# A recommender tower on one core: ScalarE copies all of tile 0's transposes, the last table's rows are placed tile by tile, and tile 1's first transposes stand ahead of a wait

## The chip, the cores and the metric

The kernel runs on one core of a Trainium2 chip. TensorE multiplies matrices into PSUM (and transposes), VectorE and ScalarE work element by element and copy PSUM to SBUF, GpSimd issues the gathers from memory, SyncE the plain transfers. Each engine takes its instructions in the order of the program and waits on semaphores. The metric is the device time of one execution in microseconds.

## The reference

For 512 samples, 26 embedding rows of 128 numbers are looked up by `ids`, one from each table; with the sample's dense row that makes 27 vectors. All 351 pairwise dot products, the dense row (twice) and a three-layer perceptron follow:

```
e = jnp.stack([tbl_0[ids[:, 0]], ..., tbl_25[ids[:, 25]]], axis=1)      # 512 x 26 x 128
sd = jnp.einsum('bfd,bd->bf', e, dense)                                 # 26 products with the dense row
ss = jnp.einsum('bfd,bgd->bfg', e, e);  pairs = ss[:, iu, ju]           # 325 pairs, f < g
h = jnp.concatenate([dense, sd, pairs, dense], axis=1)                  # 512 x 607
h = jnp.maximum(h @ W_top1 + b_top1, 0.0)                               # 512
h = jnp.maximum(h @ W_top2 + b_top2, 0.0)                               # 256
y = h @ W_top3
```

## The kernel before, in words

The samples are four tiles of 128. Everything is float32.

**Two ways to fetch rows.** The rows of 18 tables are gathered, one indirect transfer per table and tile (72 in all), by GpSimd (L306) into `vecs`, which has three slots of a tile; they come in six groups per tile: 4 vectors (the dense one and 3 gathers), 4, 4, 4, 2 and 1. The rows of the 8 small tables in `picks` are not gathered but selected by matrix products, for all 512 samples at once. For table u: ScalarE casts the table to its high part `tab_hi` (L450); TensorE spreads the ids over the partitions twice (L584 for VectorE, L587 for ScalarE); VectorE makes the first six of the eight one-hot blocks (L389; seven of ten for one table), ScalarE the last two or three in two steps (L458, L462); TensorE passes the high part through (L595) so that VectorE can form the low part `tab_lo` (L393); TensorE multiplies one-hots by the high part (L611), spreads the next table's ids, then multiplies by the low part (L620) and signals `selected`. ScalarE then places the result as column `picks[u]` of `vecsT` for all four tiles in one copy (L468, semaphore `placed`).

**Transposes.** TensorE transposes the gathered vectors of a group into one of two PSUM banks `tp` (L512): even groups bank 0, odd groups bank 1. They are copied to `vecsT`, where sample and vector alternate (L320 for the dense one, L323, and L327 for three vectors that are stored twice): bank 0 by VectorE, bank 1 by ScalarE. For tile 0 this happens during the selection: `SETUP_GROUPS` says behind which table TensorE transposes which group (groups 0 and 1 behind u = 2, then one group each behind u = 3 to 6), and the copies of `SETUP_GROUPS[u-1]` stand at the end of both engines' work for table u. TensorE may overwrite a bank only after its copy (`tp_copied`).

**Pair products.** For two samples at a time TensorE multiplies `vecsT` with itself into `gram` (L524, 64 steps of two instructions a tile, in three pieces of 48, 48 and 32). VectorE fills half of `Z` (or `Wdb`, its second buffer) from it with 16 small copies (L339), ScalarE the other half; only after these fills may the products of the next tile begin. Then come layer 1 (L537 for the dense part, L545 for the pairs), layer 2 (L555) and layer 3 (L562).

**Order.** The order of every engine is written out by hand. TensorE, after the last table: wait for `wd_ready`, `placed` and `pad_zeroed`; transposes of tile 1, groups 0 and 1; first piece of tile 0's products; transposes of tile 1, groups 2 and 3; second piece; groups 4 and 5; third piece; dense part of layer 1; transposes of tile 2, groups 0 and 1; 12 matmuls without a use (L569). Tile 1's products then alternate with the transposes of tile 2 in the same way. GpSimd gathers tile by tile and group by group without a stop; only tile 3 waits for the slot of tile 0.

Of the kernel before, what the change touches and what calls it, by code (L numbers as in the profile page):

```python
# [11 lines left out]
P = 128  # L12
# [3 lines left out]
def dlrm_tower_kernel(nc, dense, ids, tables, W1, b1, W2, b2, W3, out):  # L16
# [3 lines left out]
    NT = B // P  # L20
# [26 lines left out]
    picks = [2, 9, 11, 18, 14, 17, 19, 23]  # L47
    NPK = len(picks)
# [17 lines left out]
    GPE = NG // 2  # L66
# [19 lines left out]
    with ExitStack() as ctx:  # L86
# [15 lines left out]
        vecsT = sb("vecsT", [P, NT, P, QUAD])  # L102
# [29 lines left out]
        tp = psum("tp", [P, 2, 512])  # L132
# [177 lines left out]
        def copy_out(e, eng, copy, relu):  # L310


            def transposes(t, groups):
                for g in groups:
                    if g % 2 != e:
                        continue
                    eng.wait_ge(tp_full[e], GPE * t + g // 2 + 1)
                    bank = tp[:, e, :]
                    if g == 0:
                        copy(denseT[:, t, :].rearrange("d (j m) -> d j m", j=GS),  # L320
                             bank[:, 0:P].rearrange("d (m j) -> d j m", j=GS))
                    for n, v0, nv in runs(GROUPS[g]):
                        last = copy(vecsT[:, t, :, v0:v0 + nv],  # L323
                                    bank[:, n * P:(n + nv) * P].rearrange("d (v b) -> d b v", v=nv))
                        lo, hi = max(v0, DUP), min(v0 + nv, DUP + ND)
                        if lo < hi:
                            last = copy(vecsT[:, t, :, NV + lo - DUP:NV + hi - DUP],  # L327
                                        bank[:, (n + lo - v0) * P:(n + hi - v0) * P].rearrange(
                                            "d (v b) -> d b v", v=hi - lo))
                    last.then_inc(tp_copied[e], 1)  # L330

            def products(t):
                eng.wait_ge(gram_full, t + 1)

                def fill(j, k, n_rows, c0):

                    src = gram[QUAD * j:QUAD * j + n_rows, :, :].rearrange("r a (q x) -> r x (a q)", x=PITCH)
                    c = j % SM * NV + c0
                    return copy(Z[t % 2][QUAD * k:QUAD * k + n_rows, :, NM * j:NM * (j + 1)], src[:, c:c + ZC, :])  # L339

                for j in (2 * e, 2 * e + 1):
                    for k in range(4):
                        last = fill(j, k, QUAD, QUADS[k][2])
                    last.then_inc(lower_filled[e], 1)
                for j in (2 * e, 2 * e + 1):

                    eng.wait_ge(lower_filled[e], 2 * t + j - 2 * e + 1)
                    for k in range(4):
                        last = fill(j, k, *QUADS[k][:2])
                last.then_inc(gram_copied[e], 1)  # L350

            def layer1(t):
                eng.wait_ge(l1_full[e], t + 1)
                for n in (2 * e, 2 * e + 1):
                    last = relu(h1[:, n, :], l1_acc[t][n], cols[:, n:n + 1])
                last.then_inc(h1_ready[e], 1)

            def layer2(t):
                eng.wait_ge(l2_full[e], t + 1)
                relu(h2[:, e, :], l2_acc[e], cols[:, N1T + e:N1T + e + 1]).then_inc(h2_ready[e], 1)  # L360

            return transposes, products, layer1, layer2

        @block.vector
        def _(dve):
# [18 lines left out]
            for u in range(NPK):  # L384
                dve.wait_ge(ids_spread_dve, u + 1)
                if u >= 2:
                    dve.wait_ge(selected, u - 1)
                for r in range(RS[u] - ON_ACT[u]):
                    nc.vector.tensor_scalar(onehot[:, u % 2, r, :], wanted_dve, row_no[RS[u]][0:KP, r:r + 1],  # L389
                                            None, ALU.is_equal).then_inc(onehot_dve, 1)  # L390
                for n, (r, r1) in enumerate(CHUNKS[u]):
                    dve.wait_ge(hi_passed, chunks(u) + n + 1)
                    nc.vector.tensor_tensor(tab_lo[:, u % 2, r:r1], table[:, u % TB, r:r1],  # L393
                                            passed[(chunks(u) + n) % 2][:, 0:r1 - r], ALU.subtract).then_inc(lo_ready, 1)
                if u == 1:
                    dve.wait_ge(cols_full, 1)
                    nc.vector.tensor_copy(cols[:], tp[:, 0, 0:NR]).then_inc(cols_ready, 1)
                if u >= 1:
                    transposes(0, SETUP_GROUPS[u - 1])
            dve.wait_ge(wd_loaded, 32)  # L400
            nc.vector.tensor_tensor(Wda[:], Wda[:], Wdb[:], ALU.add).then_inc(wd_ready, 1)
            transposes(0, SETUP_GROUPS[NPK - 1])

            def layer3(t):
                dve.wait_ge(l3_full, t + 1)
# [26 lines left out]
        def _(act):  # L432
# [32 lines left out]
            def place(u):  # L465

                act.wait_ge(selected, u + 1)
                nc.scalar.copy(vecsT[:, :, :, picks[u]],  # L468
                               mlp[:, u % 2, :].rearrange("d (t b) -> d t b", b=P)).then_inc(placed, 1)

            high_part(0)
            for u in range(NPK):
# [28 lines left out]
        def _(pe):  # L501
            def transposes(t, groups):
                for g in groups:
                    e, seen = g % 2, GPE * t + g // 2
                    if seen:
                        pe.wait_ge(tp_copied[e], seen)
                    if g == 0:
                        pe.wait_ge(dense_loaded, 16)
                    pe.wait_ge(gathered[t][g], 16 * (len(GROUPS[g]) - (g == 0)))
                    for n, v in enumerate(GROUPS[g]):  # L510
                        src = vecs[:, t % SLOTS, AT[v], :] if v else dense_sb[:, t, :]
                        last = nc.tensor.transpose(tp[:, e, n * P:(n + 1) * P], src, ident[:])  # L512
                    last.then_inc(tp_full[e], 1)
# [17 lines left out]
            def layer1_dense(t):  # L531
                if t and t < NT - 1:

                    pe.wait_ge(y_copied, t)
                    pe.wait_ge(h2_ready[1], t)
                for n in range(N1T):
                    nc.tensor.matmul(l1_acc[t][n], Wda[:, n * P:(n + 1) * P], denseT[:, t, :],  # L537
                                     start=(n % 2 == 0), stop=False, skip_group_check=True)
# [60 lines left out]
            for u in range(NPK):  # L599
# [26 lines left out]
                if u == 2:  # L626
                    pe.wait_ge(cols_ready, 1)
                transposes(0, SETUP_GROUPS[u])
            pe.wait_ge(wd_ready, 1)
            pe.wait_ge(placed, NPK)  # L630
            pe.wait_ge(pad_zeroed, 1)

            transposes(1, [0, 1])
            products(0, 0, M1)
            transposes(1, [2, 3])
            products(0, M1, M2)
            transposes(1, [4, 5])
            products(0, M2, NM)
            layer1_dense(0)
            transposes(2, [0, 1])  # L640
            idle(mlp[:, 1, :], 12)
# [55 lines left out]
```

## Time and profile before

| | us |
|---|---|
| median of 3 executions | 118.86 |
| lowest, highest | 118.8, 120.92 |
| the profiled execution's own time | 119.15 |
| its span, first to last instruction | 117.3 |

| engine | busy us | share of the span |
|---|---|---|
| TensorE (PE) | 107.1 | 91% |
| TensorE weight loads (PEld) | 85.6 | 73% |
| VectorE (DVE) | 80.1 | 68% |
| ScalarE (ACT) | 66.3 | 57% |
| GpSimd (POOL) | 69.2 | 59% |

The page cuts the span in 40 slices of 2.9 us; a digit is the busy share in tenths, an average that says nothing of what an engine waits for; that is read from the chain of waits, the timeline and the groups of instructions. The selection of the 8 tables fills slices 2 to 19, the rest is the pair products and the layers. GpSimd's digits show that it gathers evenly until slice 32:

```profile
POOL 4776776776777777777777767767767400000000
```

### The profile page before, as it was taken

What the parts mean: (1) busy time and instruction counts of PE and PEld (TensorE: products, weight loads), DVE (VectorE), ACT (ScalarE), POOL (GpSimd) and SP (SyncE); (2) the same over time, 40 slices, a digit from 0 to 9 for tenths busy, and PEclk for the clock granted to TensorE, in tenths of its full rate; (3) what the DMA queues carried; (4) which work ended last, traced back from release to release, by engine and by line L of the source; (5) the groups of instructions that cost most, each with busy time, mean ns of one, the idle gap of its engine ahead of it and who ended that gap; (6) DMA issues with size and microseconds to landing.
All of it is one profiled execution on the core that took longest, in us unless ns stands there. A gap on an engine that the chain in (4) does not pass through costs nothing.

```text
span 117.3 us, 2678 instructions
## 1 busy us (share of the span) xinstructions
PE 107.1 (91%) x1038; PEld 85.6 (73%) x1038; DVE 80.1 (68%) x188; ACT 66.3 (57%) x151; POOL 69.2 (59%) x82
## 2 busy tenths in 40 slices
PE   0779999999989999998799999979999989999992
PEld 0265658486745756665799988969899889998980
DVE  5596999998799999994435964795189413079221
ACT  7293859699863969571525933780188402178021
POOL 4776776776777777777777767767767400000000
PEclk9999999999999999999999999999999999999999
DMA  3999999998536522211211212212212100000000
GB/s 77 259 247 249 241 232 233 249 208 199 143 112 191 150 78 60 64 48 45 71 46 50 67 45 57 60 45 60 57 50 59 53 0 3 6 6 0 0 0 1
DMA packets 5079, 11.21 MB, mean 96 GB/s; under 512 B 1805, under 2 KB 2325, under 8 KB 5018
## 3 DMA queue, kind: packets, MB, share of 16 engines
q1 hardware_dynamic: 2762, 6.32, 21.7%
q0 software_dynamic: 2304, 4.72, 15.6%
q8 instruction: 8, 0.13, 0.5%
q14 instruction: 5, 0.04, 0.1%
HBM read 11.03 MB, written 0.00 MB: 94 GB/s over the span
## 4 chain that ended last, share of the span: by engine, by line
PE 57%; DVE 32%; issue 4%; DMA 3%; ACT 1%; SPq 1%; ACTq 0%
DVE onehot L389 16%; PE gram L524 14%; PE mlp L611 9%; DVE Wdb L339 8%; PE mlp L545 6%; PE tp L512 6%; PE mlp L555 5%; PE mlp L620 5%; DVE Z L339 4%; PE tp L545 3%; DMA table<-in_tbl_dram 3%; PE gram L595 2%; DVE tab_lo L393 2%; PE mlp L537 2%; PE gram L584 2%
## 5 line engine op out<-in xcount | busy, mean ns | idle before, releaser
L306 POOL DMA_INDIRECT vecs<-in_tbl_dram,ids_all x72 | 68.1, 946 | 22.8 <-issue 21.3
L389 DVE TENSOR_SCALAR onehot<-gram,row_no 125x512 fp32r<-125x512 f32 x49 | 32.9, 739 | 2.8 <-PE gram L584 2.8
L611 PE MATMUL mlp<-onehot,tab_hi 125*128 125x512 f32 x66 | 20.8, 440 | 1.0 <-DVE onehot L389 1.0
L611 PEld LDWEIGHTS mlp<-onehot,tab_hi 125*128 125x128 f32 x66 | 12.8, 203 | 7.7 <-DVE onehot L389 5.4
L524 PE MATMUL gram<-vecsT 128*64 128x54 f32 x512 | 17.0, 223 | 1.0 <-DVE Wdb L339 0.7
L524 PEld LDWEIGHTS gram<-vecsT 128*64 128x64 f32 x512 | 15.8, 138 | 2.7 <-issue 2.4
L620 PE MATMUL mlp<-onehot,tab_lo 125*128 125x512 f32 x66 | 17.2, 403 | 0.0
L458 ACT ACTIVATE onehot<-gram,row_neg 125x512 fp32r<-125x512 f32 x17 | 10.7, 685 | 9.4 <-PE gram L587 9.4
L620 PEld LDWEIGHTS mlp<-onehot,tab_lo 125*128 125x128 f32 x66 | 11.9, 188 | 4.4 <-DVE tab_lo L393 1.8
L323 DVE COPY vecsT<-tp 128x256 f32<-128x256 f32 (+1 forms) x24 | 9.2, 436 | 8.3 <-PE tp L512 8.2
L323 ACT COPY vecsT<-tp 128x128 f32<-128x128 f32 (+2 forms) x16 | 7.5, 523 | 11.3 <-PE tp L512 11.2
L339 DVE COPY Wdb<-gram 32x128 f32<-32x128 f32 (+3 forms) x32 | 9.0, 283 | 6.1 <-PE gram L524 5.6
L393 DVE TENSOR_TENSOR tab_lo<-table,gram 125x512 fp32r<-125x512 f32 (+1 forms) x17 | 10.6, 661 | 1.1 <-PE gram L595 1.1
L339 ACT COPY Wdb<-gram 32x128 f32<-32x128 f32 (+3 forms) x32 | 8.3, 258 | 4.3 <-PE gram L524 3.9
L512 PE MATMUL tp<-ident,vecs 128*128 128x128 f32 x72 | 10.5, 276 | 0.0
L450 ACT CAST tab_hi<-table 125x1024 fp32r<-125x1024 f32 (+1 forms) x8 | 8.6, 1073 | 3.4 <-DMA table<-in_tbl_dram 3.1
L339 ACT COPY Z<-gram 32x128 f32<-32x128 f32 (+3 forms) x32 | 8.3, 259 | 3.9 <-issue 2.8
L468 ACT COPY vecsT<-mlp 128x512 f32<-128x512 f32 x8 | 8.7, 1086 | 3.1 <-PE mlp L620 3.1
L339 DVE COPY Z<-gram 32x128 f32<-32x128 f32 (+3 forms) x32 | 9.0, 283 | 2.0 <-PE gram L524 0.8
L462 ACT ACTIVATE onehot<-onehot 125x512 fp32r<-125x512 f32 x17 | 9.7, 630 | 0.0
L512 PEld LDWEIGHTS tp<-ident,vecs 128*128 128x128 f32 x72 | 8.2, 141 | 0.8
L434 ACT ACTIVATE h<-mlp,cols 128x128 f32<-128x128 f32 x10 | 3.4, 366 | 8.6 <-PE mlp L555 6.8
(57 smaller groups left out, 109.0 us busy)
## 6 DMA issues: line engine op xcount, KB each, us to landing
table<-in_tbl_dram SPq DMA_DIRECT2D x7, 448.0 KB
vecs<-in_tbl_dram,ids_all POOLq DMA_INDIRECT x72, 3.5
table<-in_tbl_dram SPq DMA_DIRECT2D x1, 560.0 KB
W2s<-in_W_top_dram SPq DMA_DIRECT2D x1, 512.0 KB
Wz<-in_W_top_dram SPq DMA_DIRECT2D x25, 16.0 KB
table<-in_tbl_dram SPq DMA_DIRECT2D x7, 52.0 KB
dense_sb<-in_r_dense_features_dram SPq DMA_DIRECT2D x1, 256.0 KB, 5.6
Wda<-in_W_top_dram SPq DMA_DIRECT2D x1, 256.0 KB, 11.7
```

Of the source, the lines that this page charges most:

```text
L306: nc.gpsimd.indirect_dma_start(vecs[:, t % SLOTS, AT[v], :], None, tables[v - 1], bass.IndirectOffsetOnAxis(ids_all[:, t, v - 1:v], 0)).th ...
L323: last = copy(vecsT[:, t, :, v0:v0 + nv], bank[:, n * P:(n + nv) * P].rearrange("d (v b) -> d b v", v=nv))
L339: return copy(Z[t % 2][QUAD * k:QUAD * k + n_rows, :, NM * j:NM * (j + 1)], src[:, c:c + ZC, :])
L389: nc.vector.tensor_scalar(onehot[:, u % 2, r, :], wanted_dve, row_no[RS[u]][0:KP, r:r + 1], None, ALU.is_equal).then_inc(onehot_dve, 1)
L393: nc.vector.tensor_tensor(tab_lo[:, u % 2, r:r1], table[:, u % TB, r:r1], passed[(chunks(u) + n) % 2][:, 0:r1 - r], ALU.subtract).then_inc ...
L458: nc.scalar.activation(onehot[:, u % 2, r, :], wanted_act, ACT.Abs, bias=row_neg[RS[u]][0:KP, r:r + 1]).then_inc(apart_ready, 1)
L462: nc.scalar.activation(onehot[:, u % 2, r, :], onehot[:, u % 2, r, :].bitcast(F32), ACT.Relu, bias=1.0, scale=-1.0).then_inc(onehot_act, 1)
L512: last = nc.tensor.transpose(tp[:, e, n * P:(n + 1) * P], src, ident[:])
L524: last = nc.tensor.matmul(gram[CT * i:CT * (i + 1), m // MB, o:o + GC], vecsT[:, t, b:b + SM, :].rearrange("d b v -> d (b v)"), vecsT[:, t ...
L545: last = nc.tensor.matmul(l1_acc[t][n], Wz[:, g, n * P:(n + 1) * P], Z[t % 2][:, g, :], start=False, stop=(g == ZC - 1), skip_group_check= ...
L611: nc.tensor.matmul(mlp[:, u % 2, :], tab_hi[:, u % 2, r, :], onehot[:, u % 2, r, :], start=(r == 0), stop=False)
L620: last = nc.tensor.matmul(mlp[:, u % 2, :], tab_lo[:, u % 2, r, :], onehot[:, u % 2, r, :], start=False, stop=(r == RS[u] - 1))
```

## The change

1. `transposes` of the shared helper: for tile 0, all groups are copied by ScalarE (the helper's engine e = 1), from the bank `g % 2`, whose semaphores are used; for the other tiles nothing changes. VectorE's calls for tile 0 are gone.
2. `place`: for the last table, four copies of 128 columns, one for each tile, each with its own signal on `placed`; for the other seven tables one copy as before.
3. TensorE: `transposes(1, [0, 1])` stands ahead of the three waits. `placed >= NPK` now says that the last table's rows stand in tile 0; a wait for the last three pieces is added ahead of the dense part of layer 1.

```diff
             def transposes(t, groups):
                 for g in groups:
-                    if g % 2 != e:
+
+                    if e != (g % 2 if t else 1):
                         continue
-                    eng.wait_ge(tp_full[e], GPE * t + g // 2 + 1)
-                    bank = tp[:, e, :]
+                    eng.wait_ge(tp_full[g % 2], GPE * t + g // 2 + 1)
+                    bank = tp[:, g % 2, :]
...
-                    last.then_inc(tp_copied[e], 1)
+                    last.then_inc(tp_copied[g % 2], 1)
...
                     nc.vector.tensor_copy(cols[:], tp[:, 0, 0:NR]).then_inc(cols_ready, 1)
-                if u >= 1:
-                    transposes(0, SETUP_GROUPS[u - 1])
             dve.wait_ge(wd_loaded, 32)
             nc.vector.tensor_tensor(Wda[:], Wda[:], Wdb[:], ALU.add).then_inc(wd_ready, 1)
-            transposes(0, SETUP_GROUPS[NPK - 1])
...
             def place(u):
 
                 act.wait_ge(selected, u + 1)
-                nc.scalar.copy(vecsT[:, :, :, picks[u]],
-                               mlp[:, u % 2, :].rearrange("d (t b) -> d t b", b=P)).then_inc(placed, 1)
+
+                step = 1 if u == NPK - 1 else NT
+                for t in range(0, NT, step):
+                    nc.scalar.copy(vecsT[:, t:t + step, :, picks[u]],
+                                   mlp[:, u % 2, t * P:(t + step) * P].rearrange("d (t b) -> d t b", b=P)).then_inc(placed, 1)
...
                 transposes(0, SETUP_GROUPS[u])
+            transposes(1, [0, 1])
             pe.wait_ge(wd_ready, 1)
             pe.wait_ge(placed, NPK)
             pe.wait_ge(pad_zeroed, 1)
-
-            transposes(1, [0, 1])
             products(0, 0, M1)
             transposes(1, [2, 3])
             products(0, M1, M2)
             transposes(1, [4, 5])
             products(0, M2, NM)
+            pe.wait_ge(placed, NPK - 1 + NT)
             layer1_dense(0)
```

In the changed file the lines up to L312 keep their numbers, the transposes stand at L513, the pair products at L525.

The order on TensorE behind the last table, before (L620 are the last products of the selection, L512 the transposes of tile 1, L524 the products of tile 0):

```order
97 L620 MATMUL mlp<-onehot,tab_lo 128x512 x3
98 L512 MATMUL tp<-ident,dense_sb 128x128 [waits tp_copied0,dense_loaded,pad_zeroed,gathered1_0,placed,wd_ready]
99 L512 MATMUL tp<-ident,vecs 128x128 x3
100 L512 MATMUL tp<-ident,vecs 128x128 [waits gathered1_1,tp_copied1]
101 L512 MATMUL tp<-ident,vecs 128x128 x3
102 L524 MATMUL gram<-vecsT 64x54 [waits tp_copied1,tp_copied0]
103 L524 MATMUL gram<-vecsT 64x54 x23
```

The same place now:

```order
97 L621 MATMUL mlp<-onehot,tab_lo 128x512 x3
98 L513 MATMUL tp<-ident,dense_sb 128x128 [waits gathered1_0,dense_loaded,tp_copied0]
99 L513 MATMUL tp<-ident,vecs 128x128 x3
100 L513 MATMUL tp<-ident,vecs 128x128 [waits gathered1_1,tp_copied1]
101 L513 MATMUL tp<-ident,vecs 128x128 x3
102 L525 MATMUL gram<-vecsT 64x54 [waits tp_copied0,pad_zeroed,tp_copied1,placed,wd_ready]
103 L525 MATMUL gram<-vecsT 64x54 x23
```

The instructions are the same; `placed`, `wd_ready` and `pad_zeroed` have moved from the first transpose to the first product of tile 0.

ScalarE, from the end of table 3's work (its placing copy) to table 4's one-hots, now:

```order
23 L469 COPY vecsT<-mlp 128x512 [waits selected]
24 L321 COPY denseT<-tp 128x128 [waits tp_full0]
25 L324 COPY vecsT<-tp 128x128x2 x2
26 L328 COPY vecsT<-tp 128x128
27 L324 COPY vecsT<-tp 128x128x4 [waits tp_full1]
28 L328 COPY vecsT<-tp 128x128x2
29 L456 ACTIVATE onehot<-gram,row_neg 125x512 [waits ids_spread_act,selected]
```

Rows 24 to 26 (group 0, four instructions) stood on VectorE before, between the low part of table 3 and the one-hots of table 4; group 2 (three instructions) and group 4 (one) have moved in the same way behind tables 4 and 6.

ScalarE behind the selection of the last table, now:

```order
55 L469 COPY vecsT<-mlp 128x128 [waits selected]
56 L469 COPY vecsT<-mlp 128x128 x3
57 L324 COPY vecsT<-tp 128x128x4 [waits tp_full1,cols_ready]
58 L328 COPY vecsT<-tp 128x128x2
59 L324 COPY vecsT<-tp 128x128 [waits tp_full1]
```

Rows 55 and 56 were one copy of 512 columns; the copies of tile 1's group 1 stand behind all four.

## Rows read from the trace of the kernel before

**Rows 1.** Profile page, chain of waits, shares of the span by engine.

```profile
PE 57%; DVE 32%; issue 4%; DMA 3%; ACT 1%; SPq 1%; ACTq 0%
```

**Rows 2.** Chain in order of time: start us, us, what.

```profile
30.27 0.28 DVE denseT L320
...
55.26 1.15 issue
56.41 1.06 PE tp L512 x8
...
63.18 0.28 DVE Z L339
...
68.05 1.61 PE gram L524 x48
...
73.82 0.28 DVE Wdb L339
...
78.69 1.61 PE gram L524 x48
...
83.82 0.53 PE mlp L562 x4
```

**Rows 3.** Timeline, ScalarE behind the last table: start us, us, instruction [idle before].

```profile
55.30 1.01 ACT L468 COPY vecsT<-mlp 128x512 f32<-128x512 f32 x1 [3.09 <-PE mlp L620]
```

**Rows 4.** All gathers: ns min/median/max, first and last start us.

```profile
L306 POOL DMA_INDIRECT vecs<-in_tbl_dram,ids_all x72: 940/945/1100, 2.8 to 91.6; - x72
```

**Rows 5.** Timeline, GpSimd: two of the gathers.

```profile
30.45 0.95 POOL L306 DMA_INDIRECT vecs<-in_tbl_dram,ids_all  x1 [0.31 <-issue]
...
69.17 0.95 POOL L306 DMA_INDIRECT vecs<-in_tbl_dram,ids_all  x1 [0.30 <-issue]
```

**Rows 6.** Timeline, TensorE's spreads for VectorE and VectorE's one-hots, tables 4, 5, 7.

```profile
28.85 0.49 PE L584 MATMUL gram<-idsT,ident_r 26*125 26x512 f32 x1
...
31.48 4.00 DVE L389 TENSOR_SCALAR onehot<-gram,row_no 125x512 fp32r<-125x512 f32 x6
...
36.43 0.49 PE L584 MATMUL gram<-idsT,ident_r 26*125 26x512 f32 x1
...
37.36 4.00 DVE L389 TENSOR_SCALAR onehot<-gram,row_no 125x512 fp32r<-125x512 f32 x6
...
47.84 0.49 PE L584 MATMUL gram<-idsT,ident_r 26*125 26x512 f32 x1
...
48.37 2.07 DVE L389 TENSOR_SCALAR onehot<-gram,row_no 125x512 fp32r<-125x512 f32 x3
```

**Rows 7.** Groups of ScalarE by form: count, busy us, mean ns, idle before.

```profile
L323 ACT COPY vecsT<-tp 128x128 f32<-128x128 f32 x8 | 3.3, 412 | 10.0 <-PE tp L512 9.9
L323 ACT COPY vecsT<-tp 128x512 f32<-128x512 f32 x4 | 2.9, 737 | 1.3 <-PE tp L512 1.3
```

**Rows 8.** Timeline, ScalarE: table 4's one-hots, the placing of table 3.

```profile
30.83 1.15 ACT L462 ACTIVATE onehot<-onehot 125x512 fp32r<-125x512 f32 x2
...
33.23 1.05 ACT L468 COPY vecsT<-mlp 128x512 f32<-128x512 f32 x1
```

**Rows 9.** The four gathers that start at 65.42 to 69.17: issue to landing.

```profile
DMA to landing us min/median/max: 2.4/2.5/2.5
```

**Rows 10.** Weight loads of tile 2's groups 4, 5: ns, first and last start us.

```profile
L512 PEld LDWEIGHTS tp<-ident,vecs x3: 140/142/144, 72.1 to 72.3; 128*128 128x128 f32 x3
```

**Rows 11.** Chain in order of time: transposes of tile 3's groups 4, 5.

```profile
97.34 0.33 PE tp L512 x3
```

**Rows 12.** The gather that starts at 70.42: issue to landing.

```profile
DMA to landing us min/median/max: 3.4/3.4/3.4
```

**Rows 13.** Chain in order of time: the first two tables' high products.

```profile
7.74 3.63 PE mlp L611 x8
...
14.97 2.03 PE mlp L611 x8
```

**Rows 14.** Window table: length, busy us (x) of PE, PEld, DVE, ACT, POOL; PEclk, DMA, GB/s.

```profile
55.30:56.40 1.10, 0.00 (x0) 0.02 (x1) 0.00 (x0) 1.01 (x1) 0.94 (x1) 1.00 0.21 60
```

## The prediction

> **What bounds the kernel now.** I read the chain of waits first, then the timeline around it, then the gather queue. The chain says that TensorE carries 57% of the span and VectorE 32% [rows 1]: the two hand work to each other and no single engine is the limit. The change touches the selection stage (to 55.3 us) and the pause behind it. In the selection stage the chain runs over VectorE: its one-hot rows, and behind tables 3 and 4 its copies of tile 0's transposes (the first of them at 30.27) [rows 2]. Behind the last table stands a pause of 1.15 us in which TensorE waits for ScalarE's placing copy (55.30 + 1.01 = 56.31, start 56.41), then eight transposes, and then tile 0's products [rows 2, 3]. From there on the chain alternates: products of tile t on TensorE, then VectorE's sixteen fills of Z or Wdb (63.18 to 68.05, and 73.82 to 78.69), then products of tile t+1 [rows 2]. GpSimd is not on the chain, but it keeps a pace of its own: 72 gathers from 2.8 to 91.6 us, each 0.945 us busy and 0.30 us apart, so one starts every 1.25 us [rows 4, 5]. That pace does not change when the other engines get faster, so every wait for a gather must be looked at.
>
> **The change, part by part.**
>
> *VectorE loses seven copies of tile 0.* Behind table 3 the four copies of group 0 start at 30.27 and table 4's one-hots at 31.48, although TensorE had spread the ids for them by 28.85 + 0.49 = 29.34 [rows 2, 6]. All 31.48 - 30.27 = 1.21 us go. Behind table 6 group 4's copy costs nothing: the spread ends at 47.84 + 0.49 = 48.33 and the one-hots start at 48.37, so that 0.04 us is the hand-over and the copy lay in the wait. Behind table 4 the spread is over at 36.43 + 0.49 = 36.92; with 0.04 the one-hots could start at 36.96, and they start at 37.36 behind group 2's copies: 0.40 us go [rows 6]. Sum 1.61 us. TensorE follows, since the chain of these tables runs over VectorE's one-hots and not over TensorE.
>
> *ScalarE takes these copies over.* Its own rows price them: 0.41 us for 128 columns, 0.74 for 512 [rows 7]. I take 0.41 for each instruction moved, nearest in form (those of 256 columns lie between the two): group 0 costs 4 x 0.41 = 1.6, group 2 1.2, group 4 0.4 us. ScalarE's one-hots of table 4, ready at 30.83 + 1.15 = 31.98 now, come at 33.6 [rows 8]. TensorE asks for them after VectorE's sixth, at 30.27 + 4.00 = 34.27 [rows 2, 6]: margin 0.7 us. For table 5 ScalarE's placing shifts by 1.6 to end at 33.23 + 1.05 + 1.6 = 35.9; group 2's 1.2 us and the 2.3 us that its two one-hots take make 39.4, against 37.36 - 1.61 + 4.00 = 39.75: margin 0.3. I cost it at nothing; its cover is VectorE's 4.0 us of one-hots. If each copy of 256 columns costs as much as one of 512 (0.33 us more, three of them), 0.7 us of the 1.61 are lost.
>
> *TensorE's transposes of tile 1 (groups 0 and 1) move ahead of the wait.* They fill 1.06 us of a pause of 1.15 and the products follow. The placing copy comes in four pieces; no row shows a 128-column one from mlp. Bounds: 1.01 / 4 = 0.25 us (a quarter of the whole copy) and 1.01 us (all of it) [rows 3]; I take the 0.41 of the same width [rows 7]. Selected at 55.26 - 1.61 = 53.65, the first piece is there at 54.1, the transposes (1.06 us) end at 54.7 [rows 2]. Even at 1.0 us the first piece is hidden. The gain is the whole pause, 1.15 us. ScalarE's other three pieces now stand ahead of its copy of group 1: 53.65 + 4 x 0.41 = 55.3, + 0.74 + 0.41 = 56.4. TensorE needs it at 54.7 + 1.61 (48 products) + 0.53 (group 2, half of 1.06) = 56.8: margin 0.4. At 1.01 us a piece it would come 2.4 us later and take 2.0 us of the gain. The new wait for the last pieces (before the dense layer) comes at 60.4, against 55.3: nothing.
>
> So the fills of tile 0 would start 1.61 + 1.15 = 2.76 us earlier: at 60.42 instead of 63.18 [rows 2], and tile 1's products at 65.29 instead of 68.05.
>
> *What is late next: tile 2's gathers.* TensorE takes its work in order, and the transposes of tile 2's last groups stand between the pieces of tile 1's products. The 54th gather (group 5) starts at 69.17 [rows 5], the 53rd (the last of group 4) one step earlier, at 67.92, the 51st (the last of group 3) three, at 65.42; these gathers land 2.5 us later [rows 9], at 71.67, 70.4 and 67.9. Group 5's weight load now reads its rows at 72.3 [rows 10], 0.6 us after the landing: today nobody waits. Shifted by 2.76, TensorE would come at 69.5. It waits first for group 3 (65.29 + 1.61 + 0.53 = 67.4 wanted, 67.9 landed), then some 0.3 us for group 4, and about 1 us for group 5. With 0.04 to 0.10 us of hand-over group 5's transpose starts at about 71.75 instead of 72.3, and the last products behind it end 0.6 us earlier than now, not 2.76. That cut of 2.2 us is final: the fills of tile 1 (73.82 now) hang on it [rows 2]. The gathers of tile 3 are loose: the last starts at 91.6, lands at 94.1 and is used at 97.34 [rows 4, 11]. So 0.6 us reach the end.
>
> The sum: the profiled execution took 119.15 us (span 117.3); 119.15 - 0.6 = 118.55. The median of the runs is 118.86, 0.29 below the profiled one, so **118.86 - 0.6 = 118.3 us**. Some 2% (2.4 us) is what counts here as a difference from no change.
>
> **The rivals.**
>
> *The gather queue moves up too.* If VectorE's copies held GpSimd back, removing them would advance the gathers and all of 2.76 us would come: 118.86 - 2.76 = 116.1. Against it: the gather at 30.45 [rows 5], issued while VectorE copies group 0 (30.27 to 31.48), takes 0.95 us behind a pause of 0.31, against 0.945 in the median and 0.30. The Trainium skill (SBUF — State Buffer, section "SBUF: two separate sides") has a rule of this kind: while VectorE runs a copy in a two-port mode, GpSimd can't write the descriptors of its transfers. By that rule the answer would be this 116.1; the trace shows no stretched gather beside the copies. Chance 0.06.
>
> *No gain at all.* The 0.6 us rest on a landing after 2.5 us; the 55th gather, the first of tile 3, took 3.4 [rows 12]. With 3.4 for the 54th, the transpose starts at 69.17 + 3.4 + 0.08 = 72.65, 0.35 us later than now: 119.2. For it: the landings do vary. Against it: the four gathers before, the 54th with them, took 2.4 to 2.5 [rows 9], and nothing in the change touches their queue. Chance 0.11.
>
> *Slower: the clock.* TensorE would stand still four times between 65.0 and 71.7, where now nothing stops it so often. If it fell to the lower of its two levels there and stayed low through the next products, the four TensorE pieces of the chain from 78.69 to 84.35 (5.66 us) [rows 2] would stretch. No row has a granted clock under 1.00; as an estimate of the stretch from above I take the first eight products of the kernel, 3.63 us, against 2.03 for the same eight of the next table [rows 13], 1.79 (the first ones wait for one-hots too): 5.66 x 0.79 = 4.5 us, and 118.3 + 4.5 = 122.8. It decides from (2.4 + 0.6) / 0.79 = 3.8 us of such work on. Against it: the 1.10 us without any product from 55.30 on left the clock at 1.00 [rows 14], and the new stops are no longer than that and have work between them. The Trainium skill (TensorE: Matmul & The Clock Gate, section "HAM oscillation — how this bites in real kernels") warns of a kernel whose waits for transfers cooled the array again and again; that would give this 122.8. Chance 0.05.
>
> **How the numbers follow.** Forecast (tile 2's gathers bound the gain) 0.78; no gain 0.11; clock 0.05; gathers move up 0.06. The forecast's own spread: landing 2.4 us and no start-up gives 0.75 us, a late one gives 0.35; executions add 0.3 (119.15 against 118.86), and below another 0.3, since an unprofiled execution may issue its gathers 0.5% quicker (0.005 x 65 us). Whatever of the 2.76 is lost on ScalarE does not show, since only 0.6 pass. Range 117.5 to 119.2, which holds the forecast and the case without gain and leaves out the other two, 0.11. Faster by over 2% (under 116.5): 0.06. Slower by over 2%: 0.05. Within: 0.89.
>
> **What would show it.** Right: table 4's one-hots start on VectorE near 30.3, the last selection product ends near 53.7, tile 1's transposes follow without a pause, tile 0's fills start near 60.4, and a wait of TensorE for a gather (vecs) appears near 70.5 to 71.7; tile 1's fills start at 73.2. The gathers still start at 65.42, 67.92 and 69.17. Wrong: fills of tile 1 at 71 (the queue moved up, or nobody waits), pauses before the products of tables 4 or 5 ended by ScalarE, a granted clock under 1.00 around 70, or a landing over 3 us for the 54th gather.

## The result, and the profile after

The changed kernel took 121.0 us in the median of 4 executions (119.96 to 121.31), against 119.03 us for the kernel before (118.8 to 120.92): a ratio of 1.0139, 95% interval 1.0082 to 1.0196. The profiled execution took 121.31 us, span 119.4. In a later session, with ten executions of the change, it was 120.18 against 119.35 us, 1.0057 (0.9999 to 1.0115). The forecast was 118.3 us. So the change brings nothing, and by these two ratios it costs 0.6 to 1.4%.

The page of the changed kernel, chain of waits by engine:

```profile
POOL 42%; PE 32%; issue 14%; DMA 5%; DVE 4%; ACT 0%
```

GpSimd, at 0% before [rows 1], now carries 42% of the chain. Where it comes in is seen in the chain in order of time (start us, us, what):

```profile
68.30 0.94 POOL vecs L306
69.25 0.30 issue
69.55 3.96 DMA vecs<-in_tbl_dram,ids_all
73.51 0.14 issue
73.65 0.30 PE tp L513
73.95 1.46 PE gram L525 x32
75.41 4.95 PE mlp L546 x32
80.36 0.44 PE tp L513 x4
80.80 1.24 PE gram L525 x37
```

The 54th gather starts at 69.55 and lands after 3.96 us, not 2.5 [rows 9]. Group 5's transpose, wanted by TensorE since 71.8, starts at 73.65. The timeline says how long TensorE stood:

```profile
73.65 0.30 PE L513 MATMUL tp<-ident,vecs 128*128 128x128 f32 x1 [1.87 <-DMA vecs<-in_tbl_dram,ids_all]
```

Behind that stop the granted clock falls. The window table (length, busy us (x) of PE, PEld, DVE, ACT, POOL; PEclk, DMA share, GB/s):

```profile
71.80:73.60 1.80, 0.00 (x0) 0.00 (x0) 0.42 (x1) 0.00 (x0) 1.25 (x2) 1.00 0.15 39
74.50:77.80 3.30, 3.30 (x29) 3.20 (x26) 2.24 (x8) 2.24 (x9) 2.65 (x3) 0.50 0.24 60
```

At 0.50 (1.2 GHz, its lower level) TensorE takes 4.95 us for the pair products of layer 1 that take 3.57 for the next tile of the same execution, and becomes the engine that ends last there: tile 2's products start at 80.72 and not at 78.69 [rows 2]. That is 2.0 us, and the span is 119.4 - 117.3 = 2.1 us longer. The late transpose is 1.2 us of it (73.65 against 72.43 in the kernel before), the stretch at the lower clock behind it the other 0.8.

What the change was meant to do, it did. VectorE's and ScalarE's part of the timeline:

```profile
32.28 4.04 DVE L390 TENSOR_SCALAR onehot<-gram,row_no 125x512 fp32r<-125x512 f32 x6
37.80 4.04 DVE L390 TENSOR_SCALAR onehot<-gram,row_no 125x512 fp32r<-125x512 f32 x6 [0.29 <-PE gram L585]
...
55.82 1.05 ACT L469 COPY vecsT<-mlp 128x128 f32<-128x128 f32 x4 [3.12 <-PE mlp L621]
...
62.37 4.76 DVE L340 COPY Z<-gram 32x128 f32<-32x128 f32 x16 [0.77 <-PE gram L525]
```

From table 4's one-hots to table 5's it is 5.52 us now, 5.88 before [rows 6]. Tile 0's fills start at 62.37, 0.81 us before the 63.18 of [rows 2], and not the 2.76 of the sum, for a reason outside the change: in this execution TensorE opened more slowly. The first table's low products, before and after:

```profile
12.06 2.10 PE L620 MATMUL mlp<-onehot,tab_lo 125*128 125x512 f32 x8
```

```profile
12.51 3.78 PE L621 MATMUL mlp<-onehot,tab_lo 125*128 125x512 f32 x8
```

The code is the same up to there, and so is the work. Executions of the kernel before fall into two heaps (in one session 20 of 31 between 118.67 and 119.95 us, 11 between 120.72 and 122.15), and I take the slower opening for most of the upper one, though no profile of that kernel shows it; three of the 11 have a fallen clock (a mean of 0.985 or 0.986). This is why its median moves between sessions. The ratios leave out executions over 1.5% above the fastest of their kernel, and with them nearly the whole upper heap of the kernel before; with every execution of the later session counted the means are 119.86 before and 120.11 after, 0.2% apart.

### The profile page after: what moved, and what is told of

Read it like the earlier page. It is cut to its first block, busy times and chain, and to the rows that moved or that the text cites. A ratio compares the mean times of both kernels' runs of the same rounds, so it can differ in the third digit from the quotient of the medians.

```text
span 119.4 us, 2680 instructions
## 1 busy us (share of the span) xinstructions
PE 109.4 (92%) x1038; PEld 88.6 (74%) x1038; DVE 78.1 (65%) x180; ACT 68.1 (57%) x162; POOL 69.5 (58%) x82
## 4 chain that ended last, share of the span: by engine, by line
POOL 42%; PE 32%; issue 14%; DMA 5%; DVE 4%; ACT 0%
POOL vecs L306 42%; PE mlp L546 10%; PE gram L525 8%; PE mlp L556 5%; DVE Wdb L340 4%; DMA vecs<-in_tbl_dram,ids_all 3%; PE tp L546 3%; PE tp L513 2%; PE mlp L538 2%; DMA ids_all<-in_ids_dram 2%; PE mlp L563 1%; DVE y L404 1%; PE gram L563 0%; ACT h L432 0%
## 5 line engine op out<-in xcount | busy, mean ns | idle before, releaser
L612 PE MATMUL mlp<-onehot,tab_hi 125*128 125x512 f32 x66 | 19.5, 433 | 0.5 <-DVE onehot L390 0.3
L621 PE MATMUL mlp<-onehot,tab_lo 125*128 125x512 f32 x66 | 18.8, 432 | 0.0
L525 PE MATMUL gram<-vecsT 128*64 128x54 f32 x512 | 17.4, 226 | 0.3 <-DVE Z L340 0.3
L525 PEld LDWEIGHTS gram<-vecsT 128*64 128x64 f32 x512 | 16.1, 140 | 1.9 <-issue 1.5
L324 ACT COPY vecsT<-tp 128x128 f32<-128x128 f32 (+3 forms) x22 | 10.0, 522 | 12.1 <-PE tp L513 12.0
L621 PEld LDWEIGHTS mlp<-onehot,tab_lo 125*128 125x128 f32 x66 | 12.9, 204 | 5.0 <-DVE tab_lo L394 1.5
L513 PE MATMUL tp<-ident,vecs 128*128 128x128 f32 x72 | 10.7, 276 | 1.9 <-DMA vecs<-in_tbl_dram,ids_all 1.9
L324 DVE COPY vecsT<-tp 128x256 f32<-128x256 f32 (+1 forms) x18 | 6.9, 435 | 8.3 <-PE tp L513 8.2
L469 ACT COPY vecsT<-mlp 128x512 f32<-128x512 f32 (+1 forms) x11 | 8.8, 859 | 3.1 <-PE mlp L621 3.1
L513 PEld LDWEIGHTS tp<-ident,vecs 128*128 128x128 f32 x72 | 8.3, 141 | 2.9 <-issue 2.1
L546 PE MATMUL mlp<-Z,Wz 128*128 128x128 f32 x64 | 8.9, 302 | 0.0
```

Of the source, the lines that this page charges most:

```text
L324: last = copy(vecsT[:, t, :, v0:v0 + nv], bank[:, n * P:(n + nv) * P].rearrange("d (v b) -> d b v", v=nv))
L525: last = nc.tensor.matmul(gram[CT * i:CT * (i + 1), m // MB, o:o + GC], vecsT[:, t, b:b + SM, :].rearrange("d b v -> d (b v)"), vecsT[:, t ...
L546: last = nc.tensor.matmul(l1_acc[t][n], Wz[:, g, n * P:(n + 1) * P], Z[t % 2][:, g, :], start=False, stop=(g == ZC - 1), skip_group_check= ...
L612: nc.tensor.matmul(mlp[:, u % 2, :], tab_hi[:, u % 2, r, :], onehot[:, u % 2, r, :], start=(r == 0), stop=False)
L621: last = nc.tensor.matmul(mlp[:, u % 2, :], tab_lo[:, u % 2, r, :], onehot[:, u % 2, r, :], start=False, stop=(r == RS[u] - 1))
```

## The experiments

Each ratio is to the kernel before of the same session; the sessions ran on different chips. "Opening" is the stretch up to about 17 us.

**The changed kernel once more.**

> The changed kernel once more, to see how its executions spread. Theory A (the wait for the 54th gather and the clock that falls behind it make it slower): whenever TensorE waits over 1.5 us near 72 the granted clock falls for 3.4 us and the execution takes 120.8 to 121.3; an execution with a shorter wait keeps 1.00 and takes about 120.0. Rival B (the slow opening of TensorE, which lasted until 16.4 us in the profiled execution against 11.6 before, costs the 2 us): the time follows the start of table 4's one-hots (25.0 against 23.0 us), whatever the wait near 72; an execution that opens fast takes 118.5.

Measured: ratio 1.0057 (0.9999 to 1.0115), median 120.18. The executions sort by the mean clock that each one lists: five with 1.000 took 118.99 to 119.98 us, five with 0.986 took 120.39 to 120.93. No time lies between. The medians of the two halves are 119.43 and 120.79: **executions with a fall take 1.3 to 1.4 us more, and they are half of all**. The fall is not the changed kernel's alone: the kernel before has it in 4 of the 19 executions that ran beside these ten (0.984 to 0.986; 120.92 to 121.19 us), and in 10 of 69 over four sessions. The profiled execution kept its clock and opened fast. Its waits in total (engine, line, releaser: us, times, longest), the longest of them, and its fills:

```profile
PE tp L513 <- DMA vecs<-in_tbl_dram,ids_all: 3.5, 3, 1.7
```

```profile
59.94 4.76 DVE L340 COPY Z<-gram 32x128 f32<-32x128 f32 x16 [0.77 <-PE gram L525]
...
73.11 0.30 PE L513 MATMUL tp<-ident,vecs 128*128 128x128 f32 x1 [1.69 <-DMA vecs<-in_tbl_dram,ids_all]
...
74.53 4.76 DVE L340 COPY Wdb<-gram 32x128 f32<-32x128 f32 x16 [2.64 <-PE gram L525]
```

Tile 0's fills came 3.24 us earlier than before, and tile 1's 0.7 us later. TensorE waited 1.52 us for group 3, 0.32 for group 4 and 1.69 for group 5, and the span was 118.0, 0.7 more than before, though nothing fell and the opening was fast. Rival B (the opening) is out for this execution; in the first profile the slow opening was hidden by the same waits. Theory A missed in one point: here TensorE waited more than 1.5 us and the clock stayed.

The two profiles also price the fall. The first execution took 121.31 - 119.98 = 1.33 us longer. Its group 5 was transposed 0.54 us later (73.65 against 73.11, as the gather landed later), and its tile 2 started 80.72 - 79.39 = 1.33 us later. So **the lower clock itself costs 0.8 us and the later landing 0.5**.

**The wait filled.**

```diff
-            transposes(2, [4, 5])
+            transposes(2, [4])
+            idle(mlp[:, 1, :], 8)
+            transposes(2, [5])
```

> Eight matmuls without a use (1.9 us at the full clock) stand between the transposes of tile 2's groups 4 and 5, where TensorE waits for the 54th gather. Theory A: the granted clock stays at 1.00, layer 1 of tile 0 takes 3.8 us and not 4.9, tile 2's products start about 1 us earlier than in the changed kernel: about 120.0 us (119.8 to 120.4); the late landing remains. Rival B: nothing changes, 120.8 to 121.3. If the clock does not hang on this pause, likewise 121.

Measured: median 119.83, ratio 1.0059 (1.0013 to 1.0106), and the clock at 1.000 in all ten executions, against five of ten for the changed kernel of the same session. Eight of the ten took 119.49 to 120.06; two without a fall took 120.66 and 121.11, which stays unexplained. The windows of the stop and behind it:

```profile
71.20:73.10 1.90, 1.90 (x19) 1.84 (x17) 0.42 (x1) 0.00 (x0) 1.46 (x2) 1.00 0.22 60
74.50:77.80 3.30, 3.30 (x31) 3.30 (x31) 3.11 (x12) 3.13 (x13) 2.67 (x3) 1.00 0.22 60
```

So the clock falls behind the empty stretch and not behind the filled one. Filling it brings little time back: the median is 0.35 us under the changed kernel's, 0.4 us above that of its executions whose clock held (119.43), and above the kernel before.

**Three gathers less.**

```diff
-                        if v:
+                        if v and not (t == 0 and g >= NG - 2):
...
+            for g in (NG - 2, NG - 1):
+                for v in GROUPS[g]:
+                    sp.dma_start(vecs[:, 0, AT[v], :], dense_t[:, 0, :]).then_inc(gathered[0][g], 16)
```

> Tile 0's groups 4 and 5 are not gathered (three gathers of 72 are replaced by plain transfers of the dense rows, so tile 0's results are other numbers): every later gather starts 3.75 us earlier, the last of tile 2 near 65.8. Theory A: TensorE no longer waits for a gather, the clock stays, and the fills of tile 0 and 1 come as early as the sum of 2.76 us said, less what the opening takes: 116.2 us with a fast opening, 118.2 with a slow one. Rival B with no part of the gathers: 119 to 121 as the changed kernel.

Measured: 116.29 us in the median, ratio 0.974 (0.9606 to 0.9874); three of four executions 116.03 to 116.37 (forecast 116.2 with a fast opening), one 118.08 (forecast 118.2 with a slow one; its opening was not profiled). The fills:

```profile
59.96 4.76 DVE L343 COPY Z<-gram 32x128 f32<-32x128 f32 x16 [0.77 <-PE gram L528]
70.59 4.77 DVE L343 COPY Wdb<-gram 32x128 f32<-32x128 f32 x16 [0.77 <-PE gram L528]
```

Tile 0's fills start where the changed kernel's did, and tile 1's at 70.59 instead of 74.53. **The whole gain of the change is there as soon as the gathers are not in its way.** The kernel before with three gathers less was not run; GpSimd has no share in its chain [rows 1].

**Tile 1's last products ahead of the late gathers**, VectorE and ScalarE copying groups 4 and 5 in the middle of tile 1's fills.

```diff
             products(1, M1, M2)
-            transposes(2, [4, 5])
             products(1, M2, NM)
...
-            layer1_pairs(0, range(N1T))
+            layer1_pairs(0, [0, 1])
+            transposes(2, [4, 5])
+            layer1_pairs(0, [2, 3])
             transposes(3, [0])
...
                     last.then_inc(lower_filled[e], 1)
+                if t == 1:
+                    transposes(2, [NG - 2, NG - 1])
...
-            transposes(2, range(NG))
+            transposes(2, range(NG - 2))
             products(1)
```

> Tile 1's last products stand ahead of the transposes of tile 2's groups 4 and 5, which move into the middle of layer 1 of tile 0; VectorE and ScalarE copy these two groups between the lower and the upper fills of tile 1 (0.42 us more there). Theory A: the wait for the 54th gather lies beside the fills, the clock stays at 1.00, and tile 1's fills start near 72.4 with a slow opening, 71.1 with a fast one (73.8 before): 117.9 or 116.6 us, faster than both kernels. Rival B: as the changed kernel but for the order, 120 to 121.

Measured: 117.29 us (117.12 to 117.73), ratio 0.9831 (0.973 to 0.9932). The 54th gather landed after 3.5 us here too, and nobody waited for it. Tile 1's fills started 0.3 us later than forecast (group 3's gather still holds TensorE for 1.52 us):

```profile
71.44 2.38 DVE L340 COPY Wdb<-gram 32x128 f32<-32x128 f32 x8 [3.74 <-PE gram L527]
```

**The fetches of instructions moved.** On the 16 transfer engines run, beside the gathers, transfers of 16 KB on the queue named "instruction" (q8): eight in an execution, each 0.9 to 1.5 us on one engine. In the kernel before the fourth starts at 71.82, 1.40 us after the 55th gather, which lands late [rows 12]; in the changed kernel at 71.00, 1.45 us after the 54th. Their windows (71 to 72 us), before and after:

```profile
q8 instruction: 1, 0.02, 5.9%
```

```profile
q8 instruction: 1, 0.02, 8.9%
```

The Trainium skill (Advanced Engine Details and Errata, section "ISA Cache") has instructions come in lines of 16 KB, 256 instructions each. The trace agrees: 2 x 1038 matmul and weight-load instructions and some 50 waits on TensorE are 8.3 such lines. From the fourth on they also come at the same places of the program: behind 980, 1234, 1450, 1756 and 1952 of TensorE's instructions in the kernel before, behind 977, 1237, 1449, 1754 and 1955 in the changed one. So TensorE's own progress sets when they run, and a kernel whose TensorE is early has them early. The test puts semaphore instructions without a use on TensorE's queue, in tables 3 to 6, where it waits anyway (two of the waits written below make one instruction; the trace has 2,776 in all, against 2,680):

```diff
                     n = r - (RS[u] - ON_ACT[u])
+                    if 3 <= u <= 6 and 2 <= r <= 4:
+                        for _ in range(2 * 8):
+                            pe.wait_ge(ident_ready, 1)
```

> The changed kernel with 96 more semaphore instructions on TensorE's queue, spread over tables 3 to 6 at places where TensorE waits for VectorE's one-hots. They do no work but move the 16 KB fetches of TensorE's instructions earlier in the program. Theory C (the 54th gather lands late because such a fetch starts 1.3 to 1.5 us after it): the fetch near 71 starts near 69.1, the 54th gather lands after 2.5 us instead of 3.3 to 4.0, and tile 1's fills start 0.8 us earlier than in the changed kernel: 119.2 us where that takes 120.0 (execution with a clock of 1.00), fewer falls of the clock. Rival D (late because of the gathers themselves or by chance): landing 3.3 to 4.0 us, time as the changed kernel.

Measured: 118.73 us, all ten executions between 118.55 and 119.00, ratio 0.9974 (0.9958 to 0.999), no fall of the clock. The fetch, from 69 to 70 us, and the landing of the 54th gather, both started at 69.28; TensorE's wait and tile 1's fills:

```profile
q8 instruction: 1, 0.02, 5.9%
...
DMA to landing us min/median/max: 2.5/2.5/2.5
...
71.45 0.72 PE L513 MATMUL tp<-ident,vecs 128*128 128x128 f32 x3 [1.17 <-DMA vecs<-in_tbl_dram,ids_all]
...
73.29 4.77 DVE L340 COPY Wdb<-gram 32x128 f32<-32x128 f32 x16 [0.97 <-PE gram L525]
```

Tile 1's fills start 1.2 us before those of the changed kernel. The fetch now stands 1.25 us behind the 53rd gather's start (68.03), and that gather's last signal comes at 71.31, after 3.3 us: TensorE still stops for 1.17 us, but for group 4, and group 5 is there when it is wanted. The next fetch started at 74.63, 1.6 us after the 57th gather, and that one took 4.0 us. **Theory C holds, and 96 instructions that do nothing make the changed kernel faster**: 118.73 against 120.18 us in different sessions, or a ratio of 0.9974 against 1.0057 to the kernel before of each, 0.8%.

The landings say how. A gather gives sixteen signals. Of the 54th gather's in the second profile of the changed kernel fifteen came between 71.88 and 72.17, and the last at 72.97. All 27 landings over 3.05 us behind 46 us, in all traces, are of this kind: fifteen signals in time, and one 0.6 to 1.5 us behind them.

The opposite, on the kernel before, with 6 in place of 8:

> The kernel before with 72 more semaphore instructions on TensorE's queue in tables 3 to 6, so that the fetch of instructions at 71.8 moves to about 70.6, 1.4 us after the 54th gather's start. Theory C: now the 54th gather lands after 3.3 us or more (2.5 in the kernel before) and TensorE waits for it 0.2 to 0.6 us; the 55th lands after 2.5 (3.4 before). Rival D: the landings stay as they were. (With a slow opening all of TensorE is 2 us later and the fetch falls on a later gather, which then must be the late one.)

One execution, 119.38 us beside 119.4 for the kernel before. The fetch started at 70.34, 1.0 us after the 54th gather; landings of the 54th and the 55th, and TensorE's wait:

```profile
DMA to landing us min/median/max: 3.1/3.1/3.1
...
DMA to landing us min/median/max: 2.5/2.5/2.5
...
72.61 0.30 PE L512 MATMUL tp<-ident,vecs 128*128 128x128 f32 x1 [0.17 <-DMA vecs<-in_tbl_dram,ids_all]
```

The late landing has moved from the 55th gather to the 54th, and the kernel before now waits too, if only for 0.17 us. 3.1 is a little under the 3.3 expected, as the fetch came 1.0 and not 1.4 us behind the gather.

**The long gather.** In the changed kernel one gather takes 1.29 us and all behind it are 0.38 us later than before (69.55 against 69.17). It starts while VectorE adds the two dense weight blocks, 54.02 to 54.70:

```profile
54.22 1.29 POOL L306 DMA_INDIRECT vecs<-in_tbl_dram,ids_all  x1 [0.30 <-issue]
```

In the kernel before this addition, 53.52 to 54.20, fell almost whole between two starts (52.93 and 54.17). Without it (VectorE clears a scratch tile instead, so the dense part of layer 1 uses one block only):

```diff
-            nc.vector.tensor_tensor(Wda[:], Wda[:], Wdb[:], ALU.add).then_inc(wd_ready, 1)
+            nc.vector.memset(h2[:], 0.0).then_inc(wd_ready, 1)
```

> The changed kernel in which VectorE does not add the two weight blocks Wda and Wdb behind the last table (the dense part of layer 1 then takes only the first block, so the output is another), but clears a scratch tile. Theory E (a gather that starts while this addition runs waits for its end): no gather takes more than 1.0 us near 52, and the 54th gather starts near 69.2 instead of 69.5 to 69.7, 0.4 us earlier; with it the fills of tile 1: 119.6 us against 120.0 (clock of 1.00). Rival F (the long gather has another cause): one gather near 52 still takes 1.1 to 1.3 us and nothing moves.

Measured: 119.47 us, ratio 1.0041 (0.9997 to 1.0085); the six executions with a clock of 1.000 took 119.15 to 119.52, the four with 0.985 or 0.986 119.79 to 120.20, so a fall goes with 0.8 us here. All 72 gathers:

```profile
L306 POOL DMA_INDIRECT vecs<-in_tbl_dram,ids_all x72: 941/947/1100, 2.8 to 91.8; - x72
```

None is long but the first, and the 54th starts at 69.24. With more additions on the kernel before:

```diff
+            for n in range(3):
+                nc.vector.tensor_tensor(zeros[:], Wda[:], Wdb[:], ALU.add)
             nc.vector.tensor_tensor(Wda[:], Wda[:], Wdb[:], ALU.add).then_inc(wd_ready, 1)
```

(each with a wait for the one ahead of it).

> The kernel before with three more additions of Wda and Wdb into a scratch tile ahead of the real one: 2.7 us in which VectorE reads two SBUF tensors. Theory E: the two or three gathers that start in that time take 1.0 to 1.5 us each instead of 0.945, and all gathers behind them start 0.5 to 1.5 us later. Rival F: every gather takes 0.94 to 0.95.

One execution, 121.4 us. The timeline, and the window behind TensorE's stop:

```profile
52.87 2.14 DVE L406 TENSOR_TENSOR h<-Wda,Wdb 128x512 f32<-128x512 f32 x3
52.94 1.43 POOL L307 DMA_INDIRECT vecs<-in_tbl_dram,ids_all  x1 [0.30 <-issue]
54.67 1.14 POOL L307 DMA_INDIRECT vecs<-in_tbl_dram,ids_all  x1 [0.30 <-issue]
...
75.00:78.20 3.20, 3.20 (x21) 3.10 (x18) 2.65 (x10) 2.67 (x11) 2.59 (x3) 0.50 0.25 61
```

Two gathers are long, the 54th starts at 69.85 and lands after 3.8 us (fetch at 71.36), TensorE waits 1.83 us, and the clock falls to 0.50, as in the changed kernel. **Theory E holds.** The size fits as well: for all ten gathers that start with over 0.2 us of such an addition left (nine traces) the extra time over 0.945 us is what the addition had left to run, less 0.12 to 0.13 us; above, 54.70 - 54.22 = 0.48 left and 0.35 extra. A gather that started before the addition kept its 0.94 to 0.95. The Trainium skill (SBUF — State Buffer, section "Who interferes with whom") says that a VectorE instruction with two SBUF inputs contends with a GpSimd instruction that reads SBUF; the runs agree. The same section tells of a probe in which such an instruction did not stall transfers issued by GpSimd; here the issue itself is stretched. The copies that the prediction asked about read PSUM; this addition reads two SBUF tiles.

**The two halves of the change.** The copies alone (placing and TensorE's order as before):

> Only the copies of tile 0 are moved to ScalarE; the placing in one piece and TensorE's order are as before. Theory A: with a fast opening tile 0's fills start 1.6 us earlier than in the kernel before (61.6 or less), TensorE wants the 54th gather near 70.7 and waits 1 to 2 us for it: no gain, 119 to 120 us. Rival G (the moves are good, only TensorE's new order is bad): the 1.6 us arrive, 117.3.

119.66 us, ratio 1.0046 (1.0011 to 1.0081); one of ten executions with a fall. Its profiled execution opened slowly (table 4's one-hots at 32.24), so TensorE came late enough: no wait, landing 2.4 us, tile 1's fills at 74.29. That execution doesn't test the wait; the times speak against a gain of 1.6 us: none of the ten is below 119.23, where rival G asked for 117.3. As an estimate, the profiled execution with VectorE's 1.6 us put back would have taken 119.76 + 1.6 = 121.4 us, near the upper heap of the kernel before; so an execution that opens slowly may well gain by the move, which no pair of profiles shows.

The pause alone (VectorE keeps its copies):

> Only the pause is closed: the last table is placed tile by tile and tile 1's first transposes stand ahead of the wait; VectorE keeps its copies of tile 0. Theory A: tile 0's fills start 1.15 us earlier, TensorE wants the 54th gather near 71.2 and waits 0.5 to 2 us: 118.7 to 119.7 us, no clear gain. Rival G: the 1.15 us arrive with a fast opening, 117.7; or, if the new order itself costs, 120 and more.

119.46 us, ratio 1.0058 (1.0013 to 1.0104). The profile shows the whole mechanism with half of the change:

```profile
61.70 4.76 DVE L339 COPY Z<-gram 32x128 f32<-32x128 f32 x16 [0.77 <-issue]
...
72.75 0.30 PE L514 MATMUL tp<-ident,vecs 128*128 128x128 f32 x1 [1.65 <-DMA vecs<-in_tbl_dram,ids_all]
...
74.18 4.77 DVE L339 COPY Wdb<-gram 32x128 f32<-32x128 f32 x16 [2.61 <-issue]
```

Fills of tile 0 1.5 us earlier than before, fetch at 70.27, landing 3.4 us, a wait of 1.65, fills of tile 1 0.4 us later. Rival G is out for both halves: the pause alone runs into the same gather in its profile; that the copies alone do is argued from their times.

**Two more runs for a better kernel.** Group 3's transposes, too, behind tile 1's products:

> As the kernel with tile 1's last products ahead of the transposes of groups 4 and 5, but group 3's transposes of tile 2 also move behind tile 1's products, and those of tile 3's group 0 behind the first products of tile 2. Theory A: the wait of 1.5 us for the 51st gather goes, tile 1's fills start near 69.4 and tile 2's products near 75.0 instead of 76.6; later TensorE meets the gathers of tile 3 (the 69th lands near 90.9) and waits there: 115.7 to 117.3 us. Rival (tile 3's gathers bound the end whatever stands before): 117.3.

117.26 us, ratio 0.988 (0.9778 to 0.9982). Tile 2's products started at 74.83 as forecast, 1.8 us earlier than with the first order, and the end did not move. The wait is now in tile 3:

```profile
90.60 0.63 PE L516 MATMUL tp<-ident,vecs 128*128 128x128 f32 x4 [1.08 <-DMA vecs<-in_tbl_dram,ids_all]
```

And the first order again, with more executions:

> The kernel with tile 1's last products ahead of the transposes of tile 2's groups 4 and 5, once more and with more executions, to settle how much it gains. Theory A: what it wins does not hang on where a fetch of instructions or a fall of the clock comes, since its waits for the 54th gather lie beside the fills: again 117.1 to 117.8 us, a ratio of 0.98 to 0.99 to the kernel before. Rival: the first four executions were lucky; median 118.5 or more, with single executions over 119.

117.55 us (116.93 to 118.21), ratio 0.9873 (0.9816 to 0.993); the kernel before took 118.88 to 121.40 in that session. **This order beats both kernels**: the kernel before by 1.3 to 1.7%, and in the first of the two sessions the changed kernel (120.18) by 2.4%. The order without the rest of the change was not run.

## Why the prediction was wrong

- *VectorE's copies, 1.61 us.* Right. From table 3's one-hots to table 4's it is 7.29 us after the change (24.99 to 32.28) and was 8.51 (22.97 to 31.48): 1.22 against 1.21. Table 4 to 5: 0.36 against 0.40. Table 6: 0.
- *ScalarE carries them.* Right. Its one-hots of table 4 were ready at 34.73, VectorE's sixth at 36.3; no table waited for it. The four placing pieces took 1.05 us together, the lower of the two bounds, where I took 4 x 0.41.
- *The pause, 1.15 us.* Right in place, a little small: from table 7's one-hots to tile 0's fills it is 13.51 us (48.86 to 62.37), against 14.81 (48.37 to 63.18): 1.30.
- *The gathers of tile 2 take over.* Right: TensorE waits where and for what was said, and of 2.8 us nothing but a remainder can pass.
- ***Group 5's transpose starts at 71.75: this step failed.*** It started at 73.65 (first profile) and 73.11 (second). The term "69.17 + 2.5" was mis-sized in both parts: the queue was 0.38 and 0.51 us late, since an addition with two SBUF inputs met a gather's start (the runs without the addition and with three more of them), and the landing took 3.96 and 3.29 us, since TensorE's fetch of instructions had moved ahead with TensorE itself and fell on this gather (the two runs that shift the fetches). I had the late landing of the 55th gather in the rows and called it chance; it was the fetch at 71.8, and it would move with everything that I made earlier. "Nothing in the change touches their queue" was the false sentence, and so was "That pace does not change when the other engines get faster": 0.6 us of gain became, with the clock at 1.00, a loss of 0.4 us (119.43 against 118.99, the medians of the executions under 120 us) to 0.7 (the fills of tile 1 in the second profile).
- *The rival of the clock, chance 0.05.* Its place and mechanism were right and its chance far too small: the stop grew from the 1 us that I forecast to 1.7 to 1.9, and the clock fell in five of ten executions (and in three of the first four). Its price was 0.8 us and not 4.5: the spell at 0.50 was over by 78 us, and half of it lay beside VectorE's fills. The Trainium skill (TensorE: Matmul & The Clock Gate, section "HAM oscillation — how this bites in real kernels") described the direction, with longer waits; here the clock fell behind a stop of 1.87 us in one execution and held behind one of 1.69 us in another.
- *"No gain at all", 119.2.* Its condition (a landing of 3.4 us) is what happened; with the 0.38 us of the queue it gives 119.6, close to the 119.43 of the executions whose clock held.
- *The gathers move up.* Not seen: they moved back.
- *The range.* Its lower end takes 0.3 us from gathers issued 0.5% quicker without the profiler; no run shows that term.

With the fetch off the 54th gather most of the forecast gain is there: the profiled execution of that kernel has a span of 116.8 us against 117.3, 0.5 of the 0.6 us, though its queue is 0.11 us late and the 53rd gather is the late one. Its median, 118.73, stays 0.4 above the forecast 118.3, in a session where the kernel before took 119.25.

## What to carry to other kernels

When one queue runs at its own pace, every gain ahead of it ends at its next landing, so look for the first wait that has less slack than the gain, and put the work that does not need the landing ahead of it: the same change with tile 1's last products moved took 117.3 to 117.6 us. A row that is late once in a trace has a cause with a time of its own; ask what that cause hangs on before taking it for chance, as an earlier engine moves its own fetches too. And a slack of 0.6 us is not kept by an edit that shifts everything else by 2.8.

## What the runs showed of the hardware that I had not expected

- A 16 KB fetch of TensorE's instructions holds up a gather that started 1.0 to 1.7 us before it: the 24 such pairs behind 46 us in the traces of both kernels and the experiments have landings of 3.1 to 4.0 us. In the eleven where it started 0.4 to 0.9 us behind the gather the landing took 2.7 to 3.2. Of 168 gathers with no fetch near them all but one landed after 2.4 to 2.7 us. One landing of 3.1 us fits no pair (the 53rd gather of the kernel with the new order; its fetch came 2.65 us after it).
- A gather that starts beside a VectorE addition of two SBUF tiles takes 1.0 to 1.4 us instead of 0.945, by the rest of that addition less 0.12 to 0.13 us, and moves all later ones by as much.
- A stop of TensorE of 1.83 and 1.87 us was followed by a granted clock of 0.50, ones of 1.65 and 1.69 us were not, in one execution each; and in ten executions with the stop filled by matmuls the clock never fell. The low stretch cost 0.8 us of the execution's time.
